# First scatter of a two-layer graph kernel: loaded rows of x, rows of places and one-hots three deep instead of two

## The edit

A load now waits for the product of three groups ago. Rows of x, places and one-hots have three buffers each; group g uses buffer g mod 3. The third pair of load buffers lies in memory that is free at that time, and the third one-hot table is the buffer that only group 1 used before. The banks of PSUM, the four slots of `big` and the order of each queue stay. In the branch that is not taken, the loop takes three turns at a time, so that buffer numbers are constants.

```diff
@@ -25,6 +25,7 @@
 SPANS = FULL // SPAN
 FIRST = 20
 GATES = 3
+OUTS = 3
 RING = 4
 LAST_ROWS = 8
 LAST_HOTS = 6
@@ -210,8 +211,8 @@
         hot_b = [area(hot_at + 1024 + k * GE, [CPG, P]) for k in range(2)] + [v.rearrange("p (a b) -> p a b", b=P) for v in (bio_b, bx_b)]
         hot_w = area(hot_at + 1024, [2, CPG, P])
         hot_ahead = area(hot_at + 4928, [GE])
-        tab = area(hot_at + 2048, [2, D])
-        place_b = area(hot_at + 2560, [2, GE])
+        tabs = [area(hot_at + 2048 + k * D, [D]) for k in range(2)] + [area(hot_at + 5440, [D])]
+        places_b = [area(hot_at + 2560 + k * GE, [GE]) for k in range(2)] + [area(hot_at + 5696, [GE])]
         extra = hot_at + 3584
 
         cx, cg, ct = (area(extra + a, [n]) for a, n in ((0, D), (D, 3 * D), (4 * D, D)))
@@ -250,6 +251,20 @@
 
         def hot_flat(h):
             return hot[:, h, :, :].rearrange("p a b -> p (a b)")
+
+        def out_slot(i, s):
+
+            if isinstance(i, tuple):
+                n, r = i
+                g = RING * (PLAIN + r) + s
+                return g % OUTS, n * RING + g // OUTS
+            g = RING * i + s
+            return g % OUTS, g // OUTS
+
+        def turn_at(i):
+            return i[0] * OUTS + (PLAIN + i[1]) if isinstance(i, tuple) else i
+
+        out_tables = [hot_flat(0), hot_ahead, hot_flat(1)]
 
         def halves(v):
             return v.rearrange("p (k n) -> p k n", k=2)
@@ -394,17 +409,18 @@
             sp.wait_ge(S["prep_mm"], 4)
             sp.dma_start(cx, x[0:P, :]).then_inc(S["cx_loaded"], 16)
 
-            def out_loads(g, s):
-
-                need(sp, S["out_mm"], g - 1)
+            def out_loads(i, s):
+                g, h = RING * turn_at(i) + s, out_slot(i, s)[0]
+
+                need(sp, S["out_mm"], g - OUTS + 1)
                 r = nc.sync.value_load(low_tab[0:1, bass.ds(g, 1)]).with_bounds(min_val=0, max_val=N - P)
-                sp.dma_start(tab[:, s % 2, :], x[bass.ds(r, P), :]).then_inc(S[f"out_load{s % 2}"], 16)
-                sp.dma_start(place_b[:, s % 2, :],
-                             row_view(place_row[bass.ds(g * GE, GE)]).broadcast_to([P, GE])).then_inc(S[f"out_load{s % 2}"], 16)
+                sp.dma_start(tabs[h], x[bass.ds(r, P), :]).then_inc(S[f"out_load{h}"], 16)
+                sp.dma_start(places_b[h],
+                             row_view(place_row[bass.ds(g * GE, GE)]).broadcast_to([P, GE])).then_inc(S[f"out_load{h}"], 16)
 
             def out_turn(i, first=False):
                 for s in range(RING):
-                    out_loads(RING * i + s, s)
+                    out_loads(i, s)
                     if first and s == 1:
 
                         sp.wait_ge(S["slots_ready"], 1)
@@ -1051,22 +1068,23 @@
                 in_mm(FIRST - 1, s)
 
 
-            def out_mm(g, h, hots=None):
+            def out_mm(i, s):
+                g, h, k = RING * turn_at(i) + s, s % 2, out_slot(i, s)[0]
 
                 pe.wait_ge(S["out_hot"], g + 1)
                 need(pe, S["out_msg"], g - 1)
-                hots = hot_flat(h) if hots is None else hots
+                hots = out_tables[k]
                 for j in range(CPG):
                     b = ps[2 * h + j // 2]
                     last = nc.tensor.matmul(b[:, (j % 2) * D:(j % 2 + 1) * D], hots[:, j * P:(j + 1) * P],
-                                            tab[:, h, :], start=True, stop=True)
+                                            tabs[k], start=True, stop=True)
                 last.then_inc(S["out_mm"], 1)
 
             def out_turn(i, tiles, first=False):
                 for s in range(RING):
-                    g, h = RING * i + s, s % 2
+                    g = RING * turn_at(i) + s
                     if not (first and s < 2):
-                        out_mm(g, h)
+                        out_mm(i, s)
 
                     if s % 2:
                         pe.wait_ge(S["w_hot"], g + 1)
@@ -1738,15 +1758,17 @@
                     o = in_w_row[:, bass.ds(lows[k], P)]
                     V.tensor_tensor(o, o, ps[4][0:1, k * P:(k + 1) * P], ALU.add).then_inc(S["w_added"], 1)
 
-            def out_hots(i, s, numbers=numbers_out, hots=None):
+            def out_hots(i, s, numbers=numbers_out):
+                k, loads = out_slot(i, s)
+                i = turn_at(i)
                 g, h = RING * i + s, s % 2
 
-                dve.wait_ge(S[f"out_load{h}"], (2 * i + s // 2 + 1) * 32)
-                need(dve, S["out_mm"], g - 1)
+                dve.wait_ge(S[f"out_load{k}"], (loads + 1) * 32)
+                need(dve, S["out_mm"], g - OUTS + 1)
                 if numbers is numbers_out:
-                    V.tensor_tensor(hot_flat(h)[:, 0:GE], place_b[:, h, :], rows_out.broadcast_to([P, GE]), ALU.is_equal).then_inc(S["out_hot"], 1)
+                    V.tensor_tensor(out_tables[k][:, 0:GE], places_b[k], rows_out.broadcast_to([P, GE]), ALU.is_equal).then_inc(S["out_hot"], 1)
                 else:
-                    V.tensor_scalar(hot_flat(h) if hots is None else hots, place_b[:, h, :], pcol[:, :], None, ALU.is_equal).then_inc(S["out_hot"], 1)
+                    V.tensor_scalar(out_tables[k], places_b[k], pcol[:, :], None, ALU.is_equal).then_inc(S["out_hot"], 1)
 
                 need(dve, S[f"sent{s}"], i * 16 * CPG)
                 carry = V.tensor_copy(big[:, s, :, D:D + RW], carried[:, bass.ds(g * CPG, CPG), :])
@@ -1815,9 +1836,11 @@
                     chain(V.tensor_scalar(m, win_x, iota_w[:, bass.ds(w, 1)], diag[:, bass.ds(w, 1)], ALU.is_equal, ALU.mult))
                     chain(V.tensor_tensor(rest_code, rest_code, m, ALU.add))
                 turn_slots(Chain(dve, S["re_base"], 4 * NTP + 7), slot[:, NM:NC], rest_code, code, free)
-                out_turn(PLAIN, False, first=True)
-                with dve.Fori(PLAIN + 1, ALL) as i:
-                    out_turn(i, False)
+                for i in range(PLAIN, PLAIN + OUTS):
+                    out_turn(i, False, first=i == PLAIN)
+                with dve.Fori(1, (ALL - PLAIN) // OUTS) as m:
+                    for r in range(OUTS):
+                        out_turn((m, r), False)
                 add_weights(ALL - 1, 2)
 
                 dve.wait_ge(S["w_added"], NG)
```

More of the change, by code:

```diff
@@ L431, in _ @@
             with sp.If(general):
-                with sp.Fori(PLAIN, ALL) as i:
-                    for s in range(RING):
-                        out_loads(RING * i + s, s)
+                with sp.Fori(0, (ALL - PLAIN) // OUTS) as n:
+                    for r in range(OUTS):
+                        for s in range(RING):
+                            out_loads((n, r), s)
             for k in range(RING):
@@ L1094, in _ @@
             out_mm(0, 0)
-            out_mm(1, 1, hot_ahead)
+            out_mm(0, 1)
             in_mm(FIRST - 1, RING - 1)
@@ L1102, in _ @@
             with pe.If(general):
-                with pe.Fori(PLAIN, ALL) as i:
-                    out_turn(i, False)
+                with pe.Fori(0, (ALL - PLAIN) // OUTS) as n:
+                    for r in range(OUTS):
+                        out_turn((n, r), False)
             pe.wait_ge(S["w_summed"], 1)
@@ L1769, in out_turn @@
                     elif s == 0 and not first:
-                        add_weights(i - 1, 2)
+                        add_weights(turn_at(i) - 1, 2)
                     if s == 0 and tiles:
@@ L1784, in _ @@
             out_hots(0, 0, iota[:, :])
-            out_hots(0, 1, iota[:, :], hot_ahead)
+            out_hots(0, 1, iota[:, :])
             in_end(FIRST)
```

## What the kernel has to compute

```python
# layer 0: x (6250, 256), src, dst, iw, ow (106250,)
h = (x - mean(x)) * rsqrt(var(x) + 1e-5) * gamma + beta
a_in  = segment_sum((h @ W_in  + b_in )[src] * iw[:, None], dst, N)
a_out = segment_sum((h @ W_out + b_out)[dst] * ow[:, None], src, N)
xi, hh = concat(a_in, a_out) @ W_x2i + b_x2i, h @ W_h2h
gate, new = sigmoid(xi_i + hh_i), tanh(xi_n + hh_n)
x = layernorm(x + new + gate * (h - new))
# layer 1: standardise x per column, then
x = layernorm(x + segment_sum(edge_weight[:, None] * x_std[src], dst, N) @ weight + bias)
```

## Where the time went without the edit

| | before |
|---|---|
| median of three runs | 3492.85 us |
| the profiled execution's own time | 3487.3 us |
| its span | 3484.3 us |
| GpSimd busy over the span | 2536.9 us (73%) |
| TensorE, VectorE, ScalarE busy over the span | 2594.0, 2124.2, 1107.0 us |
| indirect DMAs of the first scatter (L546), first and last start | 438.4 and 1498.1 us |
| VectorE waiting for the row of places (L1747), 438 to 1500 us | 251.2 us, 82 times |
| VectorE waiting for a slot's old blocks to land (L1752), the same stretch | 335.5 us, 162 times |
| SyncE waiting for the product (L400), the same stretch | 405.7 us, 157 times |
| SyncE waiting for the sum of the gate rows (L424), the same stretch | 263.0 us, 49 times |

### Profiler output for the unedited kernel

One profiled execution on the slowest core, in us unless ns is written; L12 is line 12 of the kernel. 1 busy time (PEld: TensorE's weight loads), 2 busy tenths in 40 slices (PEclk: granted clock), 3 DMA queues, 4 the chain that ended last, 5 costly groups with the idle time before them and its releaser, 6 DMA issues.

```text
span 3484.3 us, 55039 instructions
## 1 busy us (share of the span) xinstructions
PE 2594.0 (74%) x11760; PEld 1901.1 (55%) x11760; DVE 2124.2 (61%) x5116; ACT 1107.0 (32%) x3598; POOL 2536.9 (73%) x2706
## 2 busy tenths in 40 slices
PE   5666776677776677699999999995666665565667
PEld 4454654454554455488888888443444443444445
DVE  7977843333343333457776777786566666666656
ACT  3343333333333333346666666560000000000004
POOL 6777677777777777777777775776777777777772
PEclk8888799999889989989999999997888878777779
DMA  6554366666666666679888998553333333333333
GB/s 174 156 149 118 108 204 210 207 208 211 209 207 209 210 208 207 192 235 292 289 289 288 295 293 253 158 169 117 105 104 104 105 106 105 105 105 105 104 105 109
DMA packets 305249, 620.75 MB, mean 178 GB/s; under 512 B 58919, under 2 KB 124397, under 8 KB 304938
## 3 DMA queue, kind: packets, MB, share of 16 engines
q0 software_dynamic: 119808, 329.02, 30.0%
q1 hardware_dynamic: 176054, 278.50, 26.2%
q10 hardware_dynamic: 9076, 9.81, 0.9%
HBM read 473.69 MB, written 143.38 MB: 177 GB/s over the span
## 4 chain that ended last, share of the span: by engine, by line
POOL 42%; PE 23%; issue 18%; DMA 10%; DVE 4%; ACT 2%; DVEq 1%; SPq 1%; ACTq 0%; POOLq 0%
POOL arena L617 22%; POOL messages L546 12%; PE ps L1121 11%; POOL arena L540 8%; PE ps L945 6%; DMA messages<-arena 6%; PE ps L1146 2%; PE ps L1061 2%; DMA arena<-messages 2%; DMA arena<-place_row 1%; ACT arena L725 1%; PE ps L1231 1%; DVE ps L1967 1%; DVE ps L1966 1%; PE ps L1184 0%
## 5 line engine op out<-in xcount | busy, mean ns | idle before, releaser
L540 POOL DMA_INDIRECT arena<-in_x,arena x832 | 793.7, 954 | 287.9 <-issue 238.0
L546 POOL DMA_INDIRECT messages<-arena x832 | 804.6, 967 | 266.3 <-issue 219.5
L617 POOL DMA_INDIRECT arena<-x_table,wh x832 | 795.4, 956 | 264.1 <-issue 253.4
L1184 PE MATMUL ps<-arena 128*128 x1760 | 594.4, 497 | 402.3 <-SPq L494 311.6
L1184 PEld LDWEIGHTS ps<-arena 128*128 128x128 f32 x1760 | 411.3, 245 | 603.4 <-issue 533.3
L1061 PE MATMUL ps<-arena 128*128 128x256 f32 x1664 | 449.5, 419 | 244.1 <-DVE arena L1747 241.3
L2134 DVE TENSOR_TENSOR node_a<-node_a,ps 128x256 f32 x880 | 370.3, 421 | 386.7 <-PE ps L1184 349.4
L945 PE MATMUL ps<-arena 128*128 128x128 f32 x3328 | 458.6, 297 | 152.1 <-ACT arena L665 90.1
L945 PEld LDWEIGHTS ps<-arena 128*128 128x128 f32 x3328 | 435.6, 209 | 224.9 <-ACT arena L665 136.7
L725 ACT ACTIVATE arena<-ps,arena 128x256 f32<-128x256 f32 x832 | 326.5, 475 | 711.3 <-PE ps L1061 583.0
L1061 PEld LDWEIGHTS ps<-arena 128*128 128x128 f32 x1664 | 328.8, 205 | 354.5 <-DVE arena L1747 287.7
(11 more groups left out here) (296 smaller groups left out, 2950.2 us busy)
## 6 DMA issues: line engine op xcount, KB each, us to landing
arena<-messages SPq DMA_DIRECT2D x464, 260.0 KB
arena<-place_row SPq DMA_DIRECT2D x208, 256.0 KB
arena<-in_x SPq DMA_DIRECT2D x304, 128.0 KB, 3.0
gate_rows<-arena SPq DMA_DIRECT2D x49, 384.0 KB, 2.4
arena<-gate_rows SPq DMA_DIRECT2D x49, 384.0 KB, 3.0
arena<-in_x,arena POOLq DMA_INDIRECT x832
messages<-arena POOLq DMA_INDIRECT x832, 3.1
arena<-x_table,wh POOLq DMA_INDIRECT x832, 2.8
```

The source lines that it names most:

```text
L540: nc.gpsimd.indirect_dma_start(out=big[:, s, j, 0:D], out_offset=None, in_=x, in_offset=bass.IndirectOffsetOnAxis(ap=ids[:, j:j + 1], axis ...
L546: nc.gpsimd.indirect_dma_start(out=messages, out_offset=bass.IndirectOffsetOnAxis(ap=ids[:, j:j + 1], axis=0), in_=big[:, s, j, :], in_off ...
L617: nc.gpsimd.indirect_dma_start(out=last_rows[:, k * CPG + j, :], out_offset=None, in_=x1_table, in_offset=bass.IndirectOffsetOnAxis(ap=bac ...
L1184: last = nc.tensor.matmul(ps[sums_banks(g) + j // 2][:, (j % 2) * D:(j % 2 + 1) * D], last_hot[h][:, j, :], last_rows[:, bass.ds(at[j], 1) ...
```

## On the chip

The kernel needs nearly the same time, 0.13% more.

The changed kernel takes 3495.27 us, the median of 34 runs (3488.48 to 3506.9); the kernel before takes 3490.22 us over 34 runs. One of these, at 4240.32 us, was in a slow state and does not enter the ratio; the others lie between 3481.89 and 3498.57 us. The ratio is 1.0013, with a 95% interval from 1.0007 to 1.002: the change makes the kernel slower, by about 5 us. The 3495.27 us lie inside the range given, but the difference is larger than its uncertainty, and the sum that was forecast went from 0 to a gain of 2.3 us, with no loss in it.

A forecast was written before the change was run, and what follows sets the result against it. GpSimd's issue of 832 indirect DMAs was taken to bound the first scatter, about 1058 us. Removed load waits lie off that path; GpSimd's long waits could give 0 to -2.3 us, so 3491 us was forecast, range 3484 to 3498 us.

The forecast's parts named there:

- the range given: Whole kernel: 3484 to 3498 us around a forecast of 3491 us; chance 0.86 for within 0.3%.
- the sum that was forecast: Whole kernel: 0 to -2.3 us, from GpSimd's long waits in the first scatter, the only time that could be won.
- prediction of no change: Whole kernel: 3491 us, no change beyond the runs' spread; chances 0.86 within 0.3%, 0.07 faster, 0.07 slower.
- the longer skipped branch costs nothing: Behind the first scatter: the longer skipped branch is passed while SyncE waits, and stages behind are not touched; no cost counted.
- the scatters set the pace: First scatter: GpSimd's issue of 832 indirect DMAs, 0.967 + 0.305 us each, 1058 us, is nearly all of the stage.
- the gain turned into another wait: First scatter: VectorE's and TensorE's load waits, 251.2 us, go, but VectorE then waits more for slots of big to land.
- the feared 2%: First scatter: earlier loads crowd the queues and lengthen each of 832 indirect DMAs by 2%, 0.02 us; kernel about 3509 us.
- most of the hole after the first two groups stays: GpSimd's second long wait, 2.64 - 0.30 = 2.3 us: load order and wait on VectorE stay, so most of it stays.

## Looking back

### Why the prediction of no change missed a real loss

**The main cause is code that is skipped.** The changed kernel is 5 us slower (3495.27 against 3490.22 us, ratio 1.0013, 1.0007 to 1.002). Not the three buffers by themselves cost this, but the branch for other inputs, whose code the change made three turns long for VectorE, TensorE and SyncE. With three buffers and this branch cut back to one turn the kernel took 3487.57 us against 3488.97 us of the kernel before on the same chip (ratio 0.9994, 0.9985 to 1.0003), and the changed kernel, timed beside it, took 3494.45 us. With the two buffers of before and the branch six turns long it took 3489.84 against 3484.46 us (1.0016, 1.0006 to 1.0025). Two buffers and three turns gave 3491.49 against 3488.97 us, 1.0007, an interval that by itself holds 1; three buffers with the branch cut back for VectorE alone gave 3486.68 against 3484.46 us, 1.0007, which holds 1 too. In all four profiles with the long branch (three or six turns) VectorE idles for 2.71 to 2.94 us between its last addition in front of the branch and its next work behind it; in the three with VectorE's branch short (one turn) for 0.42 us. This idle time is the gap.

**What the gap is.** The view of the DMA queues over just that gap (queue: packets, MB, share) shows code being fetched. For the changed kernel, from 1487.2 to 1490.2 us:

```profile
q8 instruction: 1, 0.02, 2.9%
q14 instruction: 1, 0.01, 0.7%
```

In the kernel before these two queues move nothing from 1483.7 to 1484.3 us, around its gap. The same pair of packets comes just behind it, from 1484.25 to 1487.0 us, while VectorE is at work again:

```profile
q8 instruction: 1, 0.02, 3.8%
q14 instruction: 1, 0.01, 0.9%
```

The other profiles divide in the same way. With the long branch the pair falls into the gap, and with the short one it comes behind it (from 1485.6 to 1487.0 us with all three branches short, from 1481.1 to 1483.0 us with VectorE's alone short). So a fetch of code near this place is in every profile. What only those with the long branch have is that VectorE stands still during it. Over the whole span of the changed kernel the first queue moves this:

```profile
q8 instruction: 109, 1.79, 0.2%
```

The kernel before has 107 of these packets, but the total does not single out VectorE's gap: it is 109 as well with VectorE's branch short.

With six turns the gap is no longer than with three (2.73 us). So it fits a block of code that is fetched once because the jump lands outside what was loaded, and not a price for each instruction. That reading is inferred from the packets and from the fixed length; the profile does not say for which engine a packet is, and no run moved the code by single instructions to find the border. The Trainium skill, "Advanced Engine Details and Errata", section "ISA Cache", says that a sequencer other than TensorE's holds two lines of 16 KB, 256 instructions each. The trace agrees in the size of a line: 1.79 MB in 109 packets is 16.4 KB for one. No run here shows how many lines there are.

**The step that failed** was one clause: that the longer skipped branch costs nothing, since it is passed while SyncE waits and the stages behind are not touched. SyncE does wait there, but VectorE passes the same branch, and its idle time there grew from 0.42 to 2.94 us. Its signal behind the branch lets TensorE do 98 one-column products (17.6 to 21.1 us), which let VectorE copy and then clear half of `node_c` (5.47 us), before the first tables for the next stage are made. The chain that ended last shows the end of this path. For the kernel before it goes from the next stage's gathers to TensorE (start us, us, what):

```profile
1503.18 4.71 DMA arena<-in_x,arena
...
1508.52 1.11 ACT arena L665 x3
...
1509.67 3.78 PE ps L945 x16
1513.45 2.71 PE ps L1121 x8
```

For the changed kernel it goes through the products and the memset:

```profile
1490.13 20.09 PE ps L1128 x98
1510.31 0.22 DVE in_w L1923
...
1512.06 5.47 DVE node_c L1925
...
1517.59 0.70 DVE arena L1868
...
1518.34 5.52 PE ps L1140 x16
```

In the profile of before the memset ends at 1509.13 us, in the shadow of a gather that lands at 1507.89 us and of its products until 1513.45 us. VectorE's first table is ready 3.4 us before TensorE begins to use it (1509.19 + 0.69 = 1509.88 against 1513.25 us):

```profile
1509.19 0.69 DVE L1845 TENSOR_TENSOR arena<-ps,arena 128x512 f32<-128x512 f32 x1
...
1513.25 4.65 PE L1121 MATMUL ps<-arena 128*128 128x258 f32 x16
```

In the changed kernel TensorE idles for 1.65 us until that table is there:

```profile
1518.34 5.52 PE L1140 MATMUL ps<-arena 128*128 128x258 f32 x16 [1.65 <-DVE arena L1868]
```

In the two other profiles with VectorE's branch short the table is 1.6 and 0.1 us early, and in all four with it long TensorE waits for it, 0.79 to 2.42 us. So two paths of nearly one length meet there, and the gap decides between them together with the products: in the profile of before a gap longer by 2.5 us would have fitted into the 3.4 us, had the products not taken 2.4 us more as well. That a delay there costs is shown by the kernel of before with one memset of 2.88 us more at that place: 3492.53 against 3488.97 us, ratio 1.001 (1.0 to 1.002), with TensorE waiting 2.08 us for the table. The prediction had looked only at the path through GpSimd.

**That the scatters set the pace, and that three buffers do not change it, was right.** They took 967 ns each before and 968 ns after, with 0.305 us between them both times. VectorE's wait for the row of places fell from 251.2 to 166.6 us, and its wait for slots rose from 335.5 to 407.8 us: the gain turned into another wait, as forecast. Loads that start earlier did not lengthen the scatters, so the feared 2% did not come. From the first start to the last the scatters took 1059.7 us before and 1063.0 us after, and 2.7 us of that difference is the next point.

**That most of the hole after the first two groups stays was right, and its size was not known well enough to sum with.** The hole is the time for which GpSimd idles there, ahead of its ninth scatter, and of it the prediction counted up to 2.3 us as a gain. It was 2.64 us before and 5.34 and 5.29 us in two profiles of the changed kernel, which looks like a cost of the three buffers. But three buffers gave 2.67 us with VectorE's branch short and 4.25 us with all branches short, and two buffers gave 4.24 us with the added memset. It goes with TensorE's clock. From the first scatter to TensorE's products for the third group 8.88 us pass in the four profiles with a hole of 2.64 to 2.67 us, at a mean granted clock of 1.00. In the two with 4.24 and 4.25 us it is 10.49 us at 0.84, and in the two with 5.29 and 5.34 us it is 11.58 us at 0.83 and 0.71. From 438 to 445 us the mean granted clock was 1.00 in the kernel before and 0.64 in the changed one, and the 16 products of the last group of the stage ahead took 2.05 us in the former and 3.78 us in the latter. Full speed, 2.4 GHz, is the 1.00; the mean of 0.64 is a mix with the half speed of 1.2 GHz.

**What stays open.** The gap is 2.5 us longer, it makes TensorE wait for 0.8 to 2.4 us, and the kernel is about 5 us slower. Across the kernels timed here the long branch gave 2.5 to 5.5 us and the short one -1.4 to 2.2 us, so the middle of the loss is larger than the gap. Part may be TensorE's clock. In the changed kernel TensorE is idle for 3.87 us instead of 1.35 us ahead of the 98 products, and these took 20.08 us at a mean granted clock of 0.53 instead of 17.64 us at 0.61. But with the short branch they took 19.61 and 20.56 us as well. TensorE's own longer branch may be the 0.45 us by which its products began behind VectorE's copy when VectorE's branch alone was short. Neither was timed alone with enough rounds to divide the loss.

Two more points are open. On one chip two buffers with the long branch took 3491.49 us and three buffers with it 3494.45 us. The 11 runs of each overlap (3484.63 to 3494.09 and 3489.47 to 3503.36 us), so nothing firm follows from these 3.0 us, and a cost of the buffers that shows only with the long branch is not excluded. And the two profiled executions lie 11.0 us apart, 3.3 us of it in the scatters, 3.9 us from the last scatter to the last gather of the next stage (656.8 against 660.7 us), and the rest elsewhere; in single profiles the span goes with TensorE's clock at the start of the scatters and not with the branch. That the branch costs is shown by the medians, and where the whole of it is lost is not.

### What to carry to other kernels

Code that never runs can have a price, some 5 of 3490 us here, where an engine must jump over it on a path that is nearly critical: look at each engine's idle time labelled "issue" just behind a branch, and at the packets in the instruction queues there and just behind, not only at the engine that is busiest in the stage. When a deeper buffer forces a branch to be unrolled, keep the branch's code short, or, which was not tried here, put the jump where its engine waits anyway. And where two paths of nearly one length meet between stages, a single profile's chain of waits names one of them; delay the other by a known time and measure before counting it as free.

### What the runs showed of the hardware that was not expected

At the jump over an untaken branch VectorE idled for 0.42 us with one turn of code in the loop, for 2.71 to 2.94 us with three and for 2.73 us with six. With the long branch a fetch of one block of some 16 KB falls into that gap, and with the short one it comes just behind it, while VectorE works. TensorE's products at the same place in the program took 17.64 to 21.07 us in the profiles of this case, though the products are the same, at mean granted clocks from 0.61 down to 0.50.
